# Direction inputs moved into the last layer's stream, the scan cut into halves, scores regrouped

## The diff under test

In words, in the order of the diff:

1. `ORDER` is written anew for all engines.
2. `pre` leaves stream P and the banks `P`, `Q`. It works in banks c and e (now one tensor `CE`) and in buffers of `fin`, and runs in stream D, which becomes pre(0, g+1), pre(1, g+1), last_layer(g-1). P holds `token` alone, so the next token's transposes wait for `n_ln` and not for `p_dt`. In POOL's `gather` a `yield` lets the index arithmetic and the four DMAs stand at different places.
3. Token attention: a turn now does two heads for two sequences, in two row groups of PE and two banks, and not one head for four. Its output matmuls come after its own exp.
4. The last layer's scores: 16 matmuls with 2 columns become four with 512 columns in four column groups, an ACT copy, and four with 8 columns that pick the rows.
5. The scan's three DVE instructions per step become six of half the length, each with its own semaphore count.
6. On DVE most `link`s become `tick`s, and the reader waits where it reads. Where an instruction waits for several semaphores, their order is turned round.

```diff
-    e_sp, l_sp, d_sp = tok[:, 5:7], tok[:, 7:9], tok[:, 9:11]
+    e_sp, l_sp, d_sp = fin[:, 0:2], fin[:, 3:5], fin[:, 6:8]
...
             def pre(d, g):
...
-                    if e == 0 and d:
+                    if e == 0 and g > 2 and d == 0:
+                        pe.wait_ge(s["f_osb"], g - 2)
+                    elif e == 0 and k:
                         pe.wait_ge(s["p_dt"], k)
...
-                    bk = (P, Q)[e % 2]
+                    bk = (C, E)[e % 2]
...
             def token(g):
                 if g:
-                    pe.wait_ge(s["p_dt"], 2 * g)
+                    pe.wait_ge(s["n_ln"], 4 * g)
...
-                        for j in range(SEQS):
-                            last = mm(P[:, blk(j)], ka[r, c, blk(j)], qa[r, c, blk(j)], start=True, stop=True)
+                    for j in (0, 1):
+                        at = blk(2 * a + j)
+                        for bk, hd in zip((P, Q), heads):
+                            c, r = hd // 4, slice(32 * (hd % 4), 32 * (hd % 4) + 32)
+                            last = mm(bk[:, blk(j)], ka[r, c, at], qa[r, c, at], start=True, stop=True)
...
             def last_layer(g):
-                for j in range(SEQS):
-                    for c in range(4):
-                        at = 8 * j + 2 * c
-                        last = mm(C[:, at:at + 2], prods[:, c, blk(j)], w("heads"), start=True, stop=True)
+                for c in range(4):
+                    last = mm(C[32 * c:32 * c + 2, :], w("heads"), prods[:, c], start=True, stop=True)
+                tick(last, "a_sr")
...
+                pe.wait_ge(s["a_sT"], g + 1)
                 for j in range(SEQS):
+                    last = mm(C[:, AH * j:AH * j + AH], qs[:, 0, blk(j)], pick, start=True, stop=True)
...
-            drive("PE", P=ahead(), C=whole(fold, middle), D=each(last_layer))
+            drive("PE", P=each(token), C=whole(fold, middle), D=beside())
...
-                    act.wait_ge(s["e_h"], n + i + 1)
                     if i >= 4:
                         act.wait_ge(s["e_y"], n + i - 3)
+                    act.wait_ge(s["e_h"], n + i + 1)
...
-                    link(dve, tt(out, bx, rs, ALU.mult), p + "ln")
+                    tick(tt(out, bx, rs, ALU.mult), p + "ln")
...
-                        link(dve, nc.vector.tensor_tensor_scan(flat(hs), flat(da[:, n % AHEAD]), flat(dbu[:, n % AHEAD]),
-                                                               0.0, ALU.mult, ALU.add), "a_scan")
+                        for h in range(HALVES):
+                            if st == 1:
+                                dve.wait_ge(s["a_hc"], HALVES * (n - 1) + h + 1)
+                            if st > 1:
+                                dve.wait_ge(s["a_y"], ys * k + HALVES * (st - 2) + h + 1)
+                            tick(nc.vector.tensor_tensor_scan(hs[:, h, ::step], da[:, n % AHEAD, h, ::step],
+                                                              dbu[:, n % AHEAD, h, ::step], 0.0, ALU.mult, ALU.add), "a_scan")
...
-                            link(dve, tt(hs, hs, cb, ALU.mult), "a_hc")
-                            yield
-                            tick(tt(y_sum[:, :, :], y_sum[:, :, :], hs, ALU.add), "a_y")
+                            dve.wait_ge(s["a_scan"], HALVES * n + h + 1)
+                            tick(tt(hs[:, h] if st else y_sum[:, h], hs[:, h], rows[:, n % SLOTS, 1], ALU.mult), "a_hc")
...
             def gather(g):
                 link(pool, nc.gpsimd.tensor_copy(idx2[:, :], idxf[:, 0]), "t_rows")
+                yield
                 if g:
                     pool.wait_ge(s["n_xc"], 4 * g)
                     pool.wait_ge(s["t_sth"], 16 * g)
```

More of the change, by code:

```diff
@@ L51 @@
[L51 to L57, removed]
@@ L802, in last_layer, with beside @@
                 tick(af(osb, C, ACT.Copy), "f_osb")
-            def ahead():
-                yield from token(0)
+            def beside():
                 yield from pre(0, 0)
@@ L808, in ahead @@
                     yield from pre(1, g)
+                    if g > 1:
+                        yield from last_layer(g - 2)
                     if g + 1 < groups:
-                        yield from token(g + 1)
                         yield from pre(0, g + 1)
-            drive("ACT", A=each(scan), P=ahead(), C=each(middle), D=each(last_layer))
+                yield from last_layer(groups - 2)
+                yield from last_layer(groups - 1)
+            drive("ACT", A=each(scan), P=each(token), C=each(middle), D=beside())
         @block.vector
@@ L1087, in last_layer @@
                 tick(ts(digits, E, col("digit"), 2.0, ALU.is_equal, ALU.mult), "f_dig")
-            drive("DVE", A=each(scan), P=ahead(), C=whole(fold, middle), D=each(last_layer))
+            drive("DVE", A=each(scan), P=each(token), C=whole(fold, middle), D=beside())
         @block.gpsimd
@@ L1128, in gather, with both @@
                         in_offset=bass.IndirectOffsetOnAxis(ap=idx2[:, j:j + 1], axis=0)).then_inc(s[f"t_emb{j}"], 16)
[L1130 to L1140 removed]
+            def both(g):
+                yield from pre(0, g)
+                yield from pre(1, g)
+            drive("POOL", A=each(scan), P=each(gather), D=each(both))
             for j in range(SEQS):
@@ L1194, in ahead, with beside @@
                         yield from ids(g + 1)
+                    yield from token(g)
+            def beside():
+                yield from pre(0, 0)
+                for g in range(groups):
                     yield from pre(1, g)
+                    if g > 1:
+                        yield from last_layer(g - 2)
                     if g + 1 < groups:
-                        yield from token(g + 1)
                         yield from pre(0, g + 1)
+                yield from last_layer(groups - 2)
+                yield from last_layer(groups - 1)
             def middle(g):
@@ L1234, in last_layer @@
                              osb.rearrange("p (j d) -> p j d", j=SEQS)).then_inc(s["f_done"], 16)
-            drive("SP", A=each(scan), P=ahead(), C=each(middle), D=each(last_layer))
+            drive("SP", A=each(scan), P=ahead(), C=each(middle), D=beside())
             sp.wait_ge(s["t_sth"], 16 * groups)
```

288 lines of the change are left out of this document (148 added, 140 removed).

## The computation

```python
h = tok(x)                       # embedding; 2 reversible layers: 8-head attention, gelu FFN
h = h + mamba_both_ways(ln(h))   # two directions: in_proj, conv, silu, scan of 16 states; FFN
h = h + moe(ln(h))               # router over 8 experts, top 2, each 128-512-128 with gelu
h = h + attention(ln(h))         # 8 heads of 64
h = h + nibble_mlp(ln(h))        # tiny MLPs on decoded bits

# one direction of the scan, for each of 256 channels and 16 states:
#   h_t = exp(dt_t * A) * h_(t-1) + (dt_t * u_t) * B_t;   y_t += h_t * C_t
```

## Baseline

| | us |
|---|---|
| median of 3 runs | 4093.26 (4082.81 to 4100.47) |
| the profiled execution | 4088.82 |
| its span, first to last instruction | 4086.7 |
| DVE busy | 3514.2 (86%) |
| PE busy | 3347.3 (82%) |
| ACT busy | 2995.4 (73%) |
| POOL busy | 1522.3 (37%) |

### Its profile

One profiled execution on the slowest core, in us unless ns is written; L12 is line 12 of the kernel. 1 busy time (PEld: TensorE's weight loads), 2 busy tenths in 40 slices (PEclk: granted clock), 3 DMA queues, 4 the chain that ended last, 5 costly groups with the idle time before them and its releaser, 6 DMA issues.

```text
span 4086.7 us, 30605 instructions
## 1 busy us (share of the span) xinstructions
PE 3347.3 (82%) x8968; PEld 1544.9 (38%) x8984; DVE 3514.2 (86%) x3182; ACT 2995.4 (73%) x3852; POOL 1522.3 (37%) x708
## 2 busy tenths in 40 slices
PE   6473787888798888989888888988889898988797
PEld 4141433434343433434343343434334343433232
DVE  1489988989899999999999899999999999898832
ACT  2454887878878787787978877787888888885532
POOL 0335344343433435343433534343343434333200
PEclk7666788898989898898989988898898989897897
DMA  1233333334333343333433233434334343433310
GB/s 60 60 88 91 103 117 91 116 89 113 109 107 114 89 122 93 111 102 106 114 101 119 83 114 98 114 101 107 114 90 125 92 123 93 114 108 99 111 44 13
DMA packets 200823, 404.53 MB, mean 99 GB/s; under 512 B 17744, under 2 KB 26064, under 8 KB 200400
## 3 DMA queue, kind: packets, MB, share of 16 engines
q1 hardware_dynamic: 198608, 398.38, 34.3%
q0 software_dynamic: 2048, 4.20, 0.4%
HBM read 387.58 MB, written 14.94 MB: 98 GB/s over the span
## 4 chain that ended last, share of the span: by engine, by line
DVE 37%; PE 26%; ACT 22%; issue 9%; POOL 4%; DMA 1%; DVEq 0%; another core or an unknown queue 0%; POOLq 0%; SPq 0%; ACTq 0%
DVE states L846 16%; DVE states L854 6%; PE bank_a L506 6%; ACT tok L635 5%; ACT L635 5%; PE bank_b L517 4%; ACT decay L635 4%; DVE y_sum L856 4%; ACT L631 3%; ACT middle L635 3%; PE bank_p L405 2%; PE bank_p L357 2%; PE bank_p L415 2%; POOL dbu L1104 2%; PE bank_e L549 1%
## 5 line engine op out<-in xcount | busy, mean ns | idle before, releaser
L1104 POOL TENSOR_TENSOR dbu<-dtu,bc_rows 128x1024 f32<-128x1024 f32 x512 | 1215.8, 2379 | 1990.4 <-DMA bc_rows<-bc_scratch 1122.0
L846 DVE TENSOR_TENSOR_SCAN states<-decay,dbu 128x1024 f32<-128x1024 f32 x512 | 1290.0, 2519 | 54.3 <-POOL dbu L1104 18.8
L506 PE MATMUL bank_a<-middle,experts 128*128 128x512 f32 x1024 | 643.7, 715 | 147.8 <-ACT middle L635 144.1
L635 ACT ACTIVATE middle<-bank_a,columns 128x512 f32<-128x512 f32 x608 | 418.1, 688 | 435.5 <-PE bank_a L506 332.3
L635 ACT ACTIVATE decay<-dt,neg_a 128x508 f32<-128x508 f32 x1024 | 666.9, 707 | 67.9 <-DVE states L846 58.5
L517 PE MATMUL bank_b<-middle,experts 128*128 128x512 f32 x1024 | 607.7, 680 | 31.5 <-DVE middle L1018 28.5
L635 ACT ACT_TABLE_LOAD x474 | 608.1, 1283 | 29.7 <-PEq L282 16.4
L854 DVE TENSOR_TENSOR states<-states,bc_rows 128x1024 f32<-128x1024 f32 x480 | 591.0, 1231 | 14.3
L856 DVE TENSOR_TENSOR y_sum<-y_sum,states 128x1024 f32<-128x1024 f32 x480 | 585.0, 1219 | 15.2
L631 ACT ACT_TABLE_LOAD x304 | 390.0, 1283 | 41.3 <-DVE states L846 16.1
L506 PEld LDWEIGHTS bank_a<-middle,experts 128*128 128x128 f32 x1024 | 204.3, 219 | 460.7 <-issue 235.9
(11 more groups left out here) (212 smaller groups left out, 4425.8 us busy)
## 6 DMA issues: line engine op xcount, KB each, us to landing
bc_rows<-bc_scratch SPq DMA_DIRECT2D x512, 512.0 KB, 5.0
experts<-ew SPq DMA_DIRECT2D x128, 512.0 KB, 6.5
comb_rows<-comb_scratch SPq DMA_DIRECT2D x128, 256.0 KB, 5.5
h_scratch<-tok SPq DMA_DIRECT2D x16, 256.0 KB, 4.3
x_scratch<-xin SPq DMA_DIRECT2D x16, 256.0 KB, 2.6
xr<-x_scratch SPq DMA_DIRECT2D x16, 256.0 KB, 5.8
h<-h_scratch SPq DMA_DIRECT2D x16, 256.0 KB, 7.6
out<-last SPq DMA_DIRECT2D x16, 256.0 KB, 2.4
```

What stands on the lines that cost most here:

```text
L506: tick(mm(A, EW[:, e % 2, 128 * c:128 * c + 128], s_xn, start=True, stop=True), "e_h")
L635: return nc.scalar.activation(out, in_, func, **more)
L846: link(dve, nc.vector.tensor_tensor_scan(flat(hs), flat(da[:, n % AHEAD]), flat(dbu[:, n % AHEAD]), 0.0, ALU.mult, ALU.add), "a_scan")
L1104: tick(nc.gpsimd.tensor_tensor(dbu[:, n % AHEAD], dtu[:, k % 2], b, ALU.mult), "a_dbu")
```

## Measured

Change in run time: -2.3%.

The changed kernel takes 3997.14 us (median of 4 runs, 3992.17 to 3997.32) where the kernel before takes 4094.17 (median of 4). The ratio is 0.9769, 95% interval 0.975 to 0.9788: 97 us faster, where 114 were forecast.

The account below looks back on a forecast made before the run. DVE, busy 94% of a 235.2 us period, was taken to set it. Terms summed to -7.8 a period, -109 over 14, -114 with the ends: 3975, or 3979 on the median's scale; range 3800 to 4115.

Parts of the forecast that it names:

- The scan by halves: DVE's scan steps: half instructions overlap, taking 147.4 us a period for 150.9, so -3.5; other end, all linked, +19.0.
- +2.5: POOL and the scan: `dbu` 0.21 us too long for the halves in some 12 steps a period; ends 0 and +6.7.
- Links: On DVE, 41 instructions a period lose theirs; some 36 save 0.12 us each, -4.3 a period; other end 0.
- The change of direction: Where the scan turns, the gather's DMAs hold POOL and cost DVE 8.2 us a period; moving them gives -6.
- The burst only moves: Bound of 0 where the scan turns: the gather's DMAs on POOL shift elsewhere and nothing is gained.
- The next token's chain: PE's transposes wait for gathered rows, 15.5 us, of which DVE's work covers 11.8: +3.5 a period; ends 0 and +15.5.
- What lies beside the path: ACT's table loads (106 us fewer) and PE's token scores (0 to -8 a period): counted as nothing, the engines having slack.
- The end: The last layer's scores at the run's end go from 3.63 us to some 5.9: +2.3 once.
- (1): Rival: no overlap on DVE, halves at linked price, links give nothing; +19 a period, some 4360 us; chance 0.06.
- (2): Rival: late `dbu` on POOL holds up second half scans; at 8 of 32 steps some 4245 us; chance 0.10.
- (3): Rival: PE and ACT set the period, DVE only waits longer; time stays at 4075 to 4110 us; chance 0.12.
- (4): Rival: the scan's turn gives all 8.2, gather covered, named waits vanish; -18.7 a period, some 3822 us; chance 0.14.

Follow-up runs that it names:

- half_sums_before: The kernel before with the scan's sums on half of their columns, the other half left out; 4076.9 us against 4087.5 beside it, ratio 0.9977.
- whole_scan: The changed kernel with the scan's six half instructions put back to three whole ones, still without links; 4029.2 us, ratio to the kernel before 0.9835.
- halves_in_before: The kernel before with only the scan by halves, order, streams and links elsewhere untouched; 4058.9 us against 4096.3 beside it, ratio 0.9915.
- links_back: The changed kernel with the link put back on the 40 DVE instructions a period outside the scan; 4025.8 us, ratio to the kernel before 0.9846.
- linked_halves: The changed kernel with a link on every half scan and half product, sums as they are; 4176.4 us, ratio to the kernel before 1.0188.
- half_decay: The changed kernel with ACT's decay on half of its columns from the fourth step on; 3942.6 us, ratio to the kernel before 0.965.
- half_experts: The changed kernel with the second expert matmul on half its columns for seven of eight experts; 4004.4 us, ratio to the kernel before 0.9791.

## Afterwards

### Why the prediction was right, and where not

The time and the sign came out: 3997 in a range of 3800 to 4115 around 3979. That the time came out so near is in part luck. A full period fell by 5.1 us and not by 7.8, and of the terms behind the sum most were off, with errors of both signs. Its premise, that DVE sets the period, fell in `half_sums_before`.

**The scan by halves: the prices were right, the worth was low.** 1.12 and 0.60 were measured for the forecast 1.14 and 0.60. The net of -3.5 and +2.5, 1.0 a period, was 2.0 (`whole_scan`) to 2.3 (`halves_in_before`). Both parts of it were too small, and that is luck too: against `whole_scan` the halves add 6.2 of stretch for the +2.5, and yet DVE's busy time and unnamed gaps together are 1.9 a period less, so that some 8 were saved for the -3.5. Nor is the stretch 0.21 in twelve steps, as forecast; it is up to some 2 us in a few steps. Without the softplus pair's work, which the prediction left out of this term, 4.3 of the 10.8 a period go, and with the rows B fetched early 4.6.

**Links: right in sign, half in size.** 29 us for 65, by `links_back`. The price of 0.12 from the earlier trace rows is what a link costs DVE in `linked_halves`; the links outside the scan cost it 0.08 each, and 28 of those 50 us came out of waits that it has anyway. The term took every one of them as on the path.

**The change of direction: wrong.** The step took 6 of 8.2 us. Of these 8.2, 2.9 were a wait for ACT's gelu, which moving the gather doesn't touch. The 6.56-us scan is gone, as forecast, but at the same turn DVE now waits 3.9 for `bank_b` in nearly every period and the second scan takes 3.62. Named waits and stretched scans, summed at both turns from the end of a direction's last scan but one to the end of the next one's third, are 11.9 us a period before and 10.9 now; summed to the end of the fifth, where the softplus pair stands, 12.9 and 16.1. "The burst only moves", the bound of 0, is nearest to what happened, with PE, and ACT behind it, in POOL's place: a stall that goes leaves the next one standing there.

**The next token's chain: wrong.** +3.5 was taken, the uncovered difference (15.5 less 11.8 is 3.7); PE waited for the gathered rows 0.4 us in ten periods. The end of 0 was the one. These two errors, -6 and +3.5, nearly made each other good.

**What lies beside the path: wrong, and the term that hid most.** Halves (32) and links (29) leave 36 of the 97 us, give or take some 25, if the parts add up, which is assumed. The parts that carry these 36 were priced at nothing because PE had 32 us free in a period and ACT 46. But `half_sums_before` shows that DVE alone did not hold the period: 133 us less of its work gave 11. What lightens the other two can then count too: ACT's busy time fell by 104 us and PE's by 195, and `half_decay` puts a quarter of ACT's cut into the time. At that rate ACT's 104 us would be some 26 us, an estimate from that run; no run put the table loads back. The split of the 36 us between ACT's loads, PE's scores, the new streams and the order was not taken apart. The clock is 0.860 before and 0.885 after, and still 0.883 with the links back or the scan whole, so most of its rise goes with this part of the change (the halves alone, in the kernel before, have 0.869).

**The end.** +2.3 was forecast; from the end of the last scan (L879 at 3797.72, 1.22 long, against the earlier trace rows) it is 201.3 us before and 196.1 after, but the profiles of the changed kernel's edits spread over 194 to 203, so that no sign is shown.

**The rivals.** (1) fell by `linked_halves`: without overlap the change would be a loss, of 179 us on the changed kernel there and not of 381, though that run leaves the sums and the work outside the scan without links. (2) is there in its mechanism, by the softplus pair and by `dbu` whose rows come late. Against it stood that most `dbu` wait for the scan; before the change 164 of the 512 did by the trace, and 260 waited for the DMA of their rows. The halves add 6.2 a period, 3.7 more than forecast, below the 7.8 at which this rival decides. (3) was taken too lightly in its premise: DVE did not hold the period alone. As a forecast of 4075 to 4110 it fell, since the halves alone already bring the kernel before to 4059. (4) did not come: DVE's named waits grew, from 471 to 500 us. Of the signs, DVE is busy 93% of a full period and not 95, and its waits for `bank_b` grew where they were to stay.

### What to carry to other kernels

When three engines are each busy 80 to 94% and wait for one another, the busiest is not yet the bound: cut some of its work in a trial run (here 4 to 7%) and see what comes back before its instructions are priced at their full length. A wait for one's own result right behind it is worth removing where something else can stand in between, and counts as a gap, not as busy time. A removed stall should be followed to the place where the next one stands, since it may take the same time back.

### Not expected of the hardware

The time of one program goes with the mean granted clock of its run. Over 37 runs of the kernel before, taken beside these experiments, the clock lies between 0.854 and 0.866; the run at 0.854 took 4106.65 us, one at 0.866 took 4082.51, and a straight line through all falls by 26 us per 0.01 (correlation -0.83). Between the two kernels the clock rises by 0.025, which would be some 65 of the 97 us by that line, but the line doesn't carry over from one program to another. `half_experts` has a clock of 0.864, 0.021 below the changed kernel, and takes 7 us longer where the line has 55. `linked_halves` has the changed kernel's work on PE, only DVE is slower, and its clock is 0.865 with 179 us more. So the clock was lower with less work on PE in the one, and with the same work in a slower program in the other; which of clock and time causes the other was not shown.
